# Attention, expert tables and experts in one launch: x normalised a tile sooner, queries evacuated ahead of x1's statistics, TensorE's tail pieces one or two units later

**Trace summary.** How to read it: one execution, slowest core, us unless ns; L and a number is a source line. 1 busy time by engine, 2 the same in 40 slices (tenths; PEclk the granted TensorE clock), 3 DMA queues, 4 the chain that set the end, 5 groups by cost and what they waited for, 6 DMA issues and landing times.

```text
span 3079.4 us, 104433 instructions
## 1 busy us (share of the span) xinstructions
PE 2648.7 (86%) x39235; PEld 1948.9 (63%) x39235; DVE 2733.0 (89%) x8176; ACT 1882.7 (61%) x3575; POOL 1893.4 (61%) x2194
## 2 busy tenths in 40 slices
PE   4677767777776564799999999999999999999999
PEld 1222332232232243688888888888888888888888
DVE  4989999899998956899999999999999999999996
ACT  5455555555545233667767767767776776676774
POOL 3999888999889901454555555455555555555554
PEclk8788888787787786899999999999999999999999
DMA  4233333333233230000000000000000000000000
GB/s 143 92 106 110 99 96 95 106 111 102 92 100 95 80 104 13 13 23 23 16 24 23 18 22 23 18 22 23 18 21 23 23 17 23 23 18 22 23 15 16
DMA packets 118569, 156.76 MB, mean 51 GB/s; under 512 B 15168, under 2 KB 82784, under 8 KB 117696
## 3 DMA queue, kind: packets, MB, share of 16 engines
q1 hardware_dynamic: 118208, 151.11, 15.5%
HBM read 104.94 MB, written 33.55 MB: 45 GB/s over the span
## 4 chain that ended last, share of the span: by engine, by line
PE 57%; DVE 2%; issue 1%; POOL 0%; DVEq 0%; ACT 0%; POOLq 0%
PE ps_h L1723 7%; PE ps_a L1737 7%; PE ps_o L1748 7%; PE ps_o L1749 7%; PE ps_o L1750 7%; PE ps_h L1725 7%; PE ps_h L1724 7%; PE ps_s L1702 5%; PE ps_s L1699 1%; DVE i L1804 0%; DVE stage L1875 0%; DVEq L1866 0%; PE ps_s L1711 0%; DVE uh L1862 0%; DVE vl L1865 0%
## 5 line engine op out<-in xcount | busy, mean ns | idle before, releaser
L1525 POOL TENSOR_TENSOR gp<-stage,gp 128x512 f16<-128x512 f32 x512 | 593.9, 1160 | 872.7 <-DVE uh L1862 507.5
L1723 PE MATMUL ps_h<-ext,down_t 128*128 128x128 f16 x4096 | 717.3, 220 | 14.4 <-ACT stage L1615 14.4
L1724 PE MATMUL ps_h<-ext,down_t 128*128 128x128 f16 x4096 | 715.9, 220 | 0.0
L1725 PE MATMUL ps_h<-ext,down_t 128*128 128x128 f16 x4096 | 715.8, 220 | 0.0
L391 POOL TENSOR_TENSOR prod<-state,q_s 128x512 f32<-128x512 f32 x512 | 642.1, 1268 | 91.5 <-DVE state L727 89.6
L1615 ACT ACTIVATE stage<-ps_h,scl 128x512 f32<-128x512 f32 x512 | 350.4, 685 | 468.3 <-PE ps_h L1725 461.8
L1748 PE MATMUL ps_o<-up_s,gp 128*128 128x256 f16 x2048 | 558.5, 273 | 5.2 <-POOL gp L1525 3.2
L1750 PE MATMUL ps_o<-up_s,gp 128*128 128x256 f16 x2048 | 558.6, 273 | 0.0
L1749 PE MATMUL ps_o<-up_s,gp 128*128 128x256 f16 x2048 | 558.5, 273 | 0.0
L1723 PEld LDWEIGHTS ps_h<-ext,down_t 128*128 128x128 f16 x4096 | 401.8, 98 | 49.3 <-ACT stage L1615 14.5
L1875 DVE SCALAR_TENSOR_TENSOR stage<-ps_a,scl,stage 128x512 f32<-128x512 f32 x512 | 381.2, 745 | 45.9 <-PE ps_a L1737 45.8
(11 more groups left out here) (230 smaller groups left out, 5359.3 us busy)
## 6 DMA issues: line engine op xcount, KB each, us to landing
v_d<-v_dram SPq DMA_DIRECT2D x192, 256.0 KB
v_s<-v_p SPq DMA_DIRECT2D x192, 64.0 KB, 2.0
x_in<-in_L_attn_x SPq DMA_DIRECT2D x16, 512.0 KB, 4.0
v_dram<-v_f SPq DMA_DIRECT2D x16, 512.0 KB, 3.1
x_res<-in_L_attn_x SPq DMA_DIRECT2D x16, 512.0 KB, 5.9
x2t_dram<-x2t SPq DMA_DIRECT2D x16, 512.0 KB, 3.0
x_dram<-x SPq DMA_DIRECT2D x16, 512.0 KB, 4.2
exs<-x2t_dram SPq DMA_DIRECT2D x64, 128.0 KB, 2.0
```

What stands on the lines that cost most here:

```text
L1525: nc.gpsimd.tensor_tensor(gp[i][:, 1, :, ts], gh[i][:, j], gp[i][:, 0, :, ts], ALU.subtract).then_inc(s_gl, 1)
L1723: nc.tensor.matmul(out_k, down_t[:, 0, c, l, :], xt[i][:, 0, c, :], start=c == 0, stop=False)
L1724: nc.tensor.matmul(out_k, down_t[:, 0, c, l, :], xt[i][:, 1, c, :], start=False, stop=False)
L1725: last = nc.tensor.matmul(out_k, down_t[:, 1, c, l, :], xt[i][:, 0, c, :], start=False, stop=c == EG - 1)
```

**Starting point.**

| | before |
|---|---|
| time, median of 3 runs | 3087.67 us |
| the profiled execution: time, span | 3081.25 us, 3079.4 us |
| 150 to 1050 us (attention), one tile | about 65 us |
| 150 to 1050 us: VectorE's kv products L712 wait for TensorE's vb L886 | 76.4 us, 83 times, longest 1.5 us |
| 600 to 750 us: busy VectorE, GpSimd, TensorE; granted clock | 134.87, 136.86, 107.66 of 150 us; 0.78 |
| 1160 to 1185 us (end of fold): TensorE busy, granted clock | 14.05 of 25 us, 0.65 |
| 1185 to 1210 us (into experts): TensorE busy, granted clock | 11.38 of 25 us, 0.53 |
| 1300 us to the end: granted clock | 1.00 |
| chain that ended last, share of the span | PE 57% |

**Computes.**

```python
def attn(x):                                   # x is already layer-normalised
    q = silu(x @ Wq); k = silu(x @ Wk); v = x @ Wv      # each (b, n, H, D), H = D = 16
    f = sigmoid(x @ Wf1 @ Wf2); g = sigmoid(x @ Wg1 @ Wg2)
    def step(S, qt, kt, vt, ft):
        S = ft[..., :, None] * S + kt[..., :, None] * vt[..., None, :]
        return S, einsum('bhk,bhkv->bhv', qt, S)
    o = scan(step) ; og = o * g
    og = og * rsqrt(mean(og * og, -1) + EPS)   # per head
    return (og * norm_weight) @ Wo

x1 = x + attn(layernorm(x))
# q of the experts: layernorm(x1) @ w_q, batch-normalised over all tokens; similarities with the
# keys; the best 8 of 64 twice, the best 8 of their sums; gelu(x . down) * softmax, times up
out = x1 + experts(layernorm(x1))
```

**Modification.** It acts in four places.

- The normalisation of x (`head_norm`, with GpSimd's `head_rstd`) is done for tile n+2 in the middle of tile n, instead of for tile n+1 at the start of tile n. x_in is free sooner.
- On ScalarE the evacuation of the two query projections stands in front of `tail_stats`, the statistics of x1.
- Several pieces of the tail move one or two units later: `tail_ms` from units 6, 7 to 7, 8; `tail_wo` from 13 to 14; `tail_x1` from 16, 17 to 17, 18; `tail_rstd` from 20 to 21; `tail_x2t` from 26, 27 to 28, 29; `tail_low` from 28, 29 to 30, 31.
- Matmuls whose results nothing reads are put into TensorE's stream at the end of attention (6 and 5), in fold (7 and 9) and at the start of experts (16).

```diff
--- before.py
+++ after.py
@@ -380,7 +380,7 @@
                     pool.wait_ge(s_scan, m * UNITS + v + 1)
                 nc.gpsimd.tensor_tensor(kv_p[:, a % 2, :], v_d[:, a % NVD, :], k_s[b][:, u // D, :], ALU.mult).then_inc(s_kvp, 1)
 
-            def heavy(n, it, b, tail, head):
+            def heavy(n, it, b, tail, head, ahead):
                 pool.wait_ge(s_ppfree, n * PP_STEPS + 9)
                 away_kv(n, it, b, AWAYS[0])
                 for u in range(UNITS):
@@ -392,20 +392,21 @@
                                             ALU.mult).then_inc(s_prod, 1)
                     if u + 3 < UNITS and away(u + 3):
                         away_kv(n, it, b, u + 3)
-                    if head and u == 0:
-                        head_rstd(n + 1)
+                    if ahead and u == 10:
+                        head_rstd(n + 2)
                     if head and u in (18, 19):
                         third_part(n + 1, u - 18)
-                    if tail and u == 20:
+                    if tail and u == 21:
                         tail_rstd(n - 1)
 
             head_rstd(0)
+            head_rstd(1)
             for g in range(EG):
                 third_part(0, g)
 
             def body(it, first, last):
-                heavy(it * 2, it, 0, not first, True)
-                heavy(it * 2 + 1, it, 1, True, not last)
+                heavy(it * 2, it, 0, not first, True, not last)
+                heavy(it * 2 + 1, it, 1, True, not last, not last)
 
             passes(pool, body)
             tail_rstd(2 * STEPS - 1)
@@ -545,12 +546,9 @@
             def during(n, b, tail, head, ahead):
 
                 if head:
-                    head_norm(n + 1)
+                    turned(n + 1, 1 - b)
                 if tail:
                     tail_sq(n - 1, 1)
-                if head:
-                    turned(n + 1, 1 - b)
-                if tail:
                     tail_rms(n - 1)
                 if head:
                     values(n + 1, 1 - b)
@@ -558,13 +556,16 @@
                     head_stats(n + 2)
                 if head:
                     second_part(n + 1)
+                if ahead:
+                    head_norm(n + 2)
+                if head:
                     thin(n + 1, 1 - b)
                 forget(n, b, 1)
-                if tail:
-                    tail_stats(n - 1)
                 if head:
                     query(n + 1, 1 - b, 0)
                     query(n + 1, 1 - b, 1)
+                if tail:
+                    tail_stats(n - 1)
                 tail_sq(n, 0)
                 if head:
                     keys(n + 1, 1 - b, 0)
@@ -587,6 +588,7 @@
                 nc.scalar.activation(w_parts[k][:, 0], w[:], ACT.Copy, scale=w_scl[:, k:k + 1]).then_inc(s_wh, 1)
             turned(0, 0)
             head_stats(1)
+            head_norm(1)
             values(0, 0)
             thin(0, 0)
             query(0, 0, 0)
@@ -753,12 +755,12 @@
                         head_rest(n + 1, 1 - b, (u - 11) // 2)
                     if tail and u in (9, 10):
                         tail_ogn(n - 1, u - 9)
-                    if tail and u in (16, 17):
-                        tail_x1(n - 1, u - 16)
+                    if tail and u in (17, 18):
+                        tail_x1(n - 1, u - 17)
                     if u == 20:
                         tail_gate(n, b, 0)
-                    if tail and u in (28, 29):
-                        tail_low(n - 1, u - 28)
+                    if tail and u in (30, 31):
+                        tail_low(n - 1, u - 30)
                 save_carry(n, b, CARRIES - 1)
 
             def both(piece, *args):
@@ -913,12 +915,12 @@
                     if cov and u < 4:
                         tail_cov(n - 2, u // 2, u % 2)
                     if tail:
-                        if u in (6, 7):
-                            tail_ms(n - 1, u - 6)
-                        if 13 <= u < 13 + SUB:
-                            tail_wo(n - 1, u - 13)
-                        if u in (26, 27):
-                            tail_x2t(n - 1, u - 26)
+                        if u in (7, 8):
+                            tail_ms(n - 1, u - 7)
+                        if 14 <= u < 14 + SUB:
+                            tail_wo(n - 1, u - 14)
+                        if u in (28, 29):
+                            tail_x2t(n - 1, u - 28)
                     if head_next:
                         if u in (4, 5):
                             head(n + 1, 1 - b, u - 4)
@@ -947,10 +949,16 @@
             for c in range(EG):
                 for half in range(2):
                     tail_cov(n - 1, c, half)
+            def keep_busy(count):
+                for _ in range(count):
+                    nc.tensor.matmul(vb[0][:], ident[:], w_o[:].rearrange("p c n -> p (c n)"), start=True, stop=True)
+
             for g in range(EG):
                 tail_ms(n, g)
+            keep_busy(6)
             for s in range(SUB):
                 tail_wo(n, s)
+            keep_busy(5)
             for c in range(EG):
                 tail_x2t(n, c)
             for c in range(EG):
@@ -1170,9 +1178,14 @@
                                             start=c == 0, stop=c == EG - 1)
                 take(last)
 
+            def keep_busy(count):
+                for _ in range(count):
+                    nc.tensor.matmul(turn[2][:], ident[:], fq[:, 0, 0:512], start=True, stop=True)
+
+            pe.wait_ge(s_dl, NDT)
+            keep_busy(7)
             pe.wait_ge(s_v, 4)
             pe.wait_ge(s_ev, step[0] - BY_ACT)
-            pe.wait_ge(s_dl, NDT)
             for half in range(2):
                 for i in range(8):
                     g = half * 8 + i
@@ -1190,6 +1203,7 @@
                     largest(1)
 
             largest(2)
+            keep_busy(9)
 
         @block.vector
         def _(dve):
@@ -1758,6 +1772,8 @@
             sims(2, 1, 0, 0, SIM_STEPS)
             hidden(0, 0, 0, 2)
             hidden(0, 0, 0, 3)
+            for _ in range(16):
+                nc.tensor.matmul(ps_o[:], ones_c[:], m_c[:, 0:512], start=True, stop=True)
             turn(0, 6)
             pe.wait_ge(s_rtf, 1)
             sims(3, 1, 1, 0, SIM_STEPS)
```

**Forecast.** VectorE was taken to set attention's pace: 4.0 us less and 1.1 us more per tile, net 2.9, some 41 us over 14 or 15 tiles; with 5 us from unread matmuls, 3087.7 - 41 - 5 = 3042 us, range 3019 to 3068.

**Effect.** Slower: a run takes 1.1% more time than it did.

The changed kernel took 3122.34 us (median of 4 runs, 3120.65 to 3123.84) against 3086.89 us before: a ratio of 1.0113, 95% interval 1.0096 to 1.0131. That is 35 us slower, where 46 us less was forecast (3042 us). The profiled execution after took 3121.45 us and has a span of 3119.6 us; before it was 3081.25 and 3079.4 us. The profiled execution of before is thus 5.6 us faster than the median of its runs, so a difference taken from the two traces can be off by some 6 us; what is known of where these 6 us lie stands in the account of the unread matmuls.

What follows compares the result with a forecast made beforehand.

Steps and rivals of the forecast that it cites:

- The new wait: Attention, spread for unit 1: stands behind 2.08 us of covariance matmuls that start after the late split; about 1.1 us per tile lost.
- The forecast gain of 4.0 us per tile: Attention: queries and normalised x ready in time, so TensorE's holds go and VectorE waits about 4.0 us less per tile.
- VectorE's waits of 1.50, 1.45 and 1.05 us: Attention, waits for TensorE's spread: first two from the query evacuation, third from normalised x; all expected to go.
- The wait of 0.86 us: Attention, spread behind the low projection: 0.86 us stays, as that piece waits for v_r wherever the output projection is.
- The late forget gate: Attention: mid-tile normalisation on ScalarE pushes its reload to about where VectorE needs it; priced at nothing, about 1.3 us in the slower case.
- the rival to the other side: Attention stalls, no GpSimd gain and unread matmuls overrunning by 10 us: about 3097 us; chance of slower 0.07.
- the late covariance: Attention, in the slower case: the late covariance matmuls, 2.08 us, stall VectorE.
- a GpSimd that gives nothing back: Attention, in the slower case: GpSimd, as busy as VectorE, gives nothing back; no separate size.
- The unread matmuls: Fold and start of experts: faster matmuls where the granted clock was 0.65 and 0.53; about 5 us won after overruns.
- the long loop of experts: Long rest of experts: bound by TensorE at full clock, so no change.

**Why the prediction was wrong.**

- **The main cause of the loss.** The transposes of the normalised x1 at units 28, 29 and their split at units 30, 31 cost all of it. With early x, queries first, the unread matmuls and these two moves the kernel took 3126.7 us, without these two moves 3077.9 us; the whole change took 3122.3 us. At the seam, where one tile ends and the next begins, TensorE does the last gate projections, the spread of v for unit 0, a reduction, the first covariance piece and the spread for unit 1 in one row. That order is the old one. With the late transposes the row starts later and runs at a lower clock. In the tiles compared the spread for unit 1 came 4.2 us later, against the end of VectorE's tile, than before: 2.2 us because the row began later, 2.0 us because it took longer. From 240 us on VectorE waited 3.5 to 3.6 us there in eight tiles, and in the other five 2.4 to 2.7 us there with 2.6 to 2.9 us some 9 us earlier.
- **The new wait was mis-sized: 1.1 us forecast, 3.61 us measured.** The step that failed is this term: I worked the wait out from the 2.08 us of covariance matmuls alone, from the moment of the split, and took everything in front of them as done in time. But the transposes, being late, made ScalarE's evacuations of them, its load of the sigmoid table behind these and the gate projections late as well, and TensorE did all of it at the lower clock: 3.78 us for four gate matmuls that took 1.98 us before, 1.94 us for the reduction that took 1.59 at this place. The granted clock of the 15 us up to the seam was 0.61 against 0.89. Some 7 us before the last gate projections TensorE had stood 2.35 us for GpSimd's product. The Trainium skill, page "TensorE: Matmul & The Clock Gate", Part 1, says that the array's clock is 1.2 GHz after idleness and 2.4 GHz when it has been busy; the two durations of the same matmuls agree. Moving only the covariance behind the spread took 27 us off the whole change (3095.5 us), a half of the 57 us lost in attention, so the place of the covariance is shown as a cause, though the waits moved about as it did so: at unit 1 VectorE waited 0.55 us instead of 3.61, at unit 30 2.72 us instead of 0.4 to 0.7. What set the clock in the whole change was not separated by a run. With early normalisation alone, where the order is the same at every seam, VectorE waited 1.1 to 1.6 us at the seven seams at which the gate projections took 3.4 to 3.8 us, and for no spread at the seven at which they took 2.0 us.
- **The forecast gain of 4.0 us per tile was taken back by other engines.** I added up VectorE's waits of 1.50, 1.45 and 1.05 us as if VectorE alone set the pace. With early x, queries first and the tail where it was, VectorE's waits for the spread fell by 2.4 us per tile; 1.37 us for kv_p, GpSimd's own product of v and k, and 0.75 us for the forget gate, which I had priced at nothing, came in, and a tile took 64.8 us against 64.9. The other 1.35 us stayed a wait for the spread, because TensorE, which no longer stood 5.50 us for the queries, stood 3.97 us for x2, the normalised x1, soon after. GpSimd had been busy 25.00 of 25 us up to the seam before, so VectorE could not run ahead of it there. I had GpSimd's 136.86 of 150 us in the table, and read it as an average; the stretch was what counted.
- **Queries first made things worse by itself (3122.6 us, against 3090.0 us of the kernel before beside it).** The second query could only be evacuated when its matmuls were done, so x1's statistics came later, and GpSimd, with no gap, reached the power of x1 5.5 us after they were done. TensorE then stood 3.77 us for x2 at unit 26 in place of 5.50 us for the queries at unit 22, nearer to the seam. Why the same kernel with early x as well holds 64.8 us per tile, although TensorE stands 3.97 us for x2 there too, is not settled. What the traces show is that with queries first alone the second group of gate projections took 2.8 to 3.7 us in the tiles from 230 us on, with 1.1 to 2.0 us of VectorE's waits for the spread behind it, and that with early x as well it took 1.98 us until 960 us, with no such wait.
- **Right, and half right.** The wait of 0.86 us in front of the low projection stays (0.87 us), since that piece waits for v_r. The late forget gate, priced at nothing, cost 0.57 us in the tile shown. Of the rival to the other side (3097 us, chance of slower 0.07) the late covariance, the late forget gate and a GpSimd that gives nothing back all came true; the sizes were too small, and the unread matmuls, which it had costing 10 us, gained.
- **Left out: the start.** Normalising the second tile before the first values are evacuated delayed the first scan from 49.2 to 55.1 us, 5.9 us that no term of the sum had; with early normalisation alone it was 6.0 us. ScalarE does the second tile's normalisation from 30.80 us on, and TensorE stands 5.92 us for v_r.
- **The unread matmuls: 5 us forecast, 17 us measured, and not where I looked.** Where they had been put in, the similarity matmuls at the start of experts took 1.46 us in each of the first three groups in place of 2.77. But from the last scan to experts' first combine only 2.0 us were won; behind them TensorE waited for the same result of ScalarE as before (5.34 us before; 3.63 us of unread matmuls and a wait of 1.74 us after). Which chain sets that stretch no run shows. 14.9 us came later, in the long loop of experts, which I had called unchanged (see the last section). The trace of before is the fastest there of four kernels without these matmuls, the other three being 5.2 to 6.0 us longer from the last scan to the end: so 17 us is the low end, and 22 us fits the medians (57 us lost in attention, 35 us in all). No run had the unread matmuls alone.
- **The sum.** +5.9 at the start, +51.2 in the tiles, -2.0 and -14.9 behind them is +40.2 us in the profiled executions, where -46 was forecast.

**What to carry to other kernels.**

A wait of the engine that looks like the pacemaker is worth something only where no other engine works without a gap; look at busy time in the stretch of the wait, not in the average over a period, before adding it to a gain. Ask too how far ahead of its reader a row of pieces ends: 0.6 us was all that the second spread had before, and the change used up 4.2. When a piece is moved later in an in-order engine, follow what hangs on its output on the other engines (here a table load and the projections behind it) as far as the seam with the next period, and put the short, urgent instruction (the spread) in front of the long one that nobody waits for. Parts of a schedule don't add: here 35.0 us for queries first alone and 33.0 us for the later tail alone, but 51.2 us for both with early normalisation, and 5.6 us for queries first with early normalisation (each between first and last scan).

**What was unexpected of the hardware.**

The loop of experts ran 14.9 us faster with the unread matmuls in front of it, at a granted clock of 1.00 in both. Before, the time from one output tile to the next alternated between 28.4 and 28.6 to 29.2 us, two tiles being one pass of the loop; after, it was 28.3 or 28.4 us each time. Waits between 1500 and 3000 us (in total, times, longest) before:

```profile
DVE stage L1875 <- PE ps_a L1737: 33.9, 52, 1.3
...
PE ps_a L1737 <- issue: 6.1, 16, 0.7
```

and after:

```profile
DVE stage L1891 <- PE ps_a L1751: 22.2, 53, 0.5
```

TensorE's matmuls into ps_a waited 16 times, up to 0.7 us, for issue before and don't after. The other kernels divide the same way: without the unread matmuls 24 to 26 such waits, 11.2 to 12.7 us in all, with them none. From the last scan to the end the four kernels with the unread matmuls took 1991.0 to 1992.5 us, the four without them 2008.5 to 2014.5 us. Since the loop's own instructions are the same, where the loop lies in the instruction stream, or how the engines enter it, may be the cause; no run here separates these, and it stays open.
